# One layer-norm chain for each row tile, and one set of transposes placed earlier

### What is the reference?

```python
x = x + ga * attention(h)                    # ends in the out projection
h = _layernorm(x, axis=-1) * (1 + cb) + sb   # second layer norm
inter = (h @ gate.T) * (h @ up.T)            # ternary weights
x = x + gb * (inter @ down.T)
```

### Which lines change?

VectorE treated tiles 0 and 1 as a pair, with one root chain for both, and tiles 2 and 3 alone. Now each of the four tiles has a chain of its own; the count of links in the semaphore chain grows with it from 48 to 60. In TensorE's stream, the transposes of tile 0 now stand ahead of the first half of the out projection of tile 3 and no longer behind it.

```diff
-    N_CHAIN_A, N_CHAIN_C = 50, 48
+    N_CHAIN_A, N_CHAIN_C = 50, 60
...
                 out_rows(2, range(G))
+                rows_t(0)
                 out_rows(3, range(G // 2))
-                rows_t(0)
                 rows_t(1)
                 out_rows(3, range(G // 2, G))
                 rows_t(2)
...
-                for ts in ((0, 1), (2,), (3,)):
+                for ts in ((0,), (1,), (2,), (3,)):
                     w = len(ts)
```

### Where does the old version spend its time?

How to read it: one execution, slowest core, us unless ns; L and a number is a source line. 1 busy time by engine, 2 the same in 40 slices (tenths; PEclk the granted TensorE clock), 3 DMA queues, 4 the chain that set the end, 5 groups by cost and what they waited for, 6 DMA issues and landing times.

```text
span 1165.5 us, 22669 instructions
## 1 busy us (share of the span) xinstructions
PE 1098.3 (94%) x6662; PEld 832.5 (71%) x6662; DVE 782.6 (67%) x2548; ACT 638.3 (55%) x1672; POOL 185.9 (16%) x422
## 2 busy tenths in 40 slices
PE   7769999998999999999898999999899999999897
PEld 1647777765877787774786887875687787875585
DVE  3768888756557888856445888875535888874522
ACT  0538887753224878762322787872423778783321
POOL 0021212101013222201003222200101322210101
PEclk9769999999999999999999999999899999999999
DMA  8911211201001000001001000000100100000000
GB/s 346 303 57 39 78 38 38 77 1 46 1 1 46 2 0 0 1 1 43 4 1 45 5 1 0 0 2 1 46 1 1 47 1 0 0 1 1 1 1 37
DMA packets 15751, 38.19 MB, mean 33 GB/s; under 512 B 2389, under 2 KB 4949, under 8 KB 14581
## 3 DMA queue, kind: packets, MB, share of 16 engines
q1 hardware_dynamic: 15672, 37.24, 9.2%
HBM read 32.99 MB, written 4.24 MB: 32 GB/s over the span
## 4 chain that ended last, share of the span: by engine, by line
PE 84%; DVE 5%; issue 2%; ACT 2%; POOL 0%; POOLq 0%; DVEq 0%; ACTq 0%
PE ps L1005 13%; PE ps L923 12%; PE ps L910 10%; PE ps L855 8%; PE ps L828 7%; PE ps L856 7%; PE ps L857 7%; PE ps L975 6%; PE ps L1026 6%; PE ps L839 4%; PE ps L294 2%; PE ps L938 1%; PE ps L948 1%; DVE ut_sb L1157 1%; PE ps L985 1%
## 5 line engine op out<-in xcount | busy, mean ns | idle before, releaser
L745 ACT ACTIVATE pr<-pr,stat 128x512 f32<-128x512 f32 (+3 forms) x512 | 281.5, 551 | 69.0 <-DVE stat L1103 69.0
L1097 DVE CUSTOM_DVE_ANT_0 pr<-ps,mask 128x512 f32<-128x512 f32 (+3 forms) x512 | 239.0, 489 | 53.5 <-PE ps L857 31.8
L855 PE MATMUL ps<-k_hi,q_hi 96*128 96x512 f32 (+3 forms) x512 | 187.4, 366 | 7.0 <-issue 3.6
L923 PE MATMUL ps<-ident,pr 128*128 128x128 f32 x1280 | 163.6, 275 | 2.8 <-ACT pr L745 2.8
L856 PE MATMUL ps<-k_lo,q_hi 96*128 96x512 f32 (+3 forms) x512 | 165.3, 323 | 0.0
L857 PE MATMUL ps<-k_hi,q_lo 96*128 96x512 f32 (+3 forms) x512 | 165.2, 323 | 0.0
L923 PEld LDWEIGHTS ps<-ident,pr 128*128 128x128 f32 x1280 | 143.5, 141 | 19.6 <-issue 16.1
L855 PEld LDWEIGHTS ps<-k_hi,q_hi 96*128 96x128 f32 x512 | 96.5, 189 | 67.5 <-issue 47.0
L760 ACT ACTIVATE pts<-ps 128x768 f32<-128x768 f32 (+1 forms) x128 | 108.6, 849 | 30.7 <-PE ps L923 30.7
L696 POOL TENSOR_TENSOR qs<-rot 128x128 f32<-128x128 f32 x128 | 58.4, 457 | 397.3 <-DVE rot L1074 397.0
L910 PE MATMUL ps<-g_sb,ut_sb 128*128 128x512 f32 x256 | 116.2, 594 | 0.0
(11 more groups left out here) (139 smaller groups left out, 1776.2 us busy)
## 6 DMA issues: line engine op xcount, KB each, us to landing
wo_g<-wo SPq DMA_DIRECT2D x8, 1024.0 KB, 4.6
x_sb<-x SPq DMA_DIRECT2D x4, 1024.0 KB, 5.7
out<-ut_sb SPq DMA_DIRECT2D x16, 256.0 KB, 2.0
gate_raw<-wg SPq DMA_DIRECT2D x1, 2752.0 KB, 23.7
up_raw<-wu SPq DMA_DIRECT2D x1, 2752.0 KB, 14.4
down_raw<-wd SPq DMA_DIRECT2D x1, 2560.0 KB, 18.4
stage<-wmod SPq DMA_DIRECT2D x2, 1024.0 KB, 6.5
stage<-wmod SPq DMA_DIRECT2D x1, 2048.0 KB, 12.2
```

What stands on the lines that cost most here:

```text
L745: m = act.activation(pp, pp, ACT.Exp, bias=stat[:, 8 + 4 * (x_ % 2) + qc:9 + 4 * (x_ % 2) + qc], scale=SCALE, accum_out=stat[:, 16 + 4 * ( ...
L855: pe.matmul(o, q_hi[0:QD, w % 2, q], k_hi[0:QD, 0:n], start=True, stop=False)
L923: m = pe.transpose(ps[:, 2 + off // 512, off % 512:off % 512 + P], pr[:, j % 2, P_OFF[qc] + kc * P:P_OFF[qc] + (kc + 1) * P], ident[:])
L1097: dve.tensor_tensor_reduce(pr[:, w % 2, P_OFF[qc]:P_OFF[qc] + n], ps[:, bank, off:off + n], mask[:, S - n:S], 1.0, NEG, ALU.add, ALU.max, ...
```

### How long did it take before?

| what | value |
|---|---|
| median of 3 runs | 1165.0 us (1164.12 to 1166.06) |
| span of the profiled execution (its time by the trace) | 1165.5 us |
| TensorE matmul busy | 1098.3 us (94%) |
| VectorE busy | 782.6 us (67%) |
| ScalarE busy | 638.3 us (55%) |
| GpSimd busy | 185.9 us (16%) |
| out projection, its share of the chain that ended last | 10% |
| mean granted TensorE clock, share of full speed | 0.973 |

### Did it help?

Change in run time: +0.43%.

The changed kernel takes 1170.92 us (median of 9 runs, 1168.0 to 1171.75); the kernel before took 1166.06 us beside it (median of 9 runs, 1164.12 to 1167.73). The ratio is 1.0043, 95% interval 1.0033 to 1.0053: the change costs about 4.9 us. The forecast was 1164.2 us, with a range of 1162.4 to 1166.6.

The account below looks back on a forecast made before the run. The prediction took TensorE to be held by VectorE. Half a microsecond of later start, 0.9 saved and some 0.3 lost at GpSimd gave 0.15 to 0.45 us per batch, 0.6 to 1.8 off 1165.0: 1164.2 us, range 1162.4 to 1166.6.

Parts of the forecast that it names:

- GpSimd's low part of tile 1: At the add of tile 3 on VectorE: GpSimd done near 1088.1, before that add; saves 0.9 us.
- its low part of tile 0: GpSimd's subtraction near 1082.85 to 1084.1 meets VectorE's add of tile 2 for some 0.3 us, handed on by the serial chain.
- tile 3 would end 0.15 us earlier: End of VectorE's work on tile 3 in a batch: near 1094.0, 0.15 us earlier, at best 0.45.
- The sentence on the other side: GpSimd's parts meet full adds or normalizations in VectorE's unbroken chain: 0.9 us per batch net, 1168.6 us; slower by over 0.2%: 0.12.
- VectorE would set the start of tile 3: Four VectorE chains in a row, 5.28 us each, start tile 3 at 1088.4, half a microsecond later, instead of TensorE.
- the prediction's 1072.54 to 1093.75: VectorE's four serial chains: tile 0 starts at 1072.54 as before, tile 3 would end at 1093.75, before GpSimd's effects.
- The times of GpSimd's work: Tile 0's low part near 1082.85 to 1084.1, tile 1's done near 1088.1, with tile 0's transposes about 3.5 us earlier.

### Why was the prediction wrong?

**The main cause.** The change makes VectorE's layer norm an unbroken run, and GpSimd's three subtractions (the low parts of tiles 0 to 2, 1.27 to 1.38 us each) then fall on VectorE operations that read two tensors from SBUF, the memory that holds the kernel's tensors. Each subtraction holds the next such operation. In the last batch an add takes 1.04 us for 0.69, one Newton operation of tile 2 1.13 us for 0.16 and one of tile 3 1.23 us for 0.16, together 2.4 us. (Newton operations are the last nine of the twelve in a root chain, each on one number per row.) The kernel before lost only 0.9 us in that way. With GpSimd's subtractions out of the seam, the changed kernel took 1162.24 us and the kernel before 1161.3, beside 1164.78 us of the unaltered kernel before: of the loss of 4.9 us, 0.9 was left.

**The step that failed.** The prediction said that GpSimd's low part of tile 1 would be done before the add of tile 3, and that its low part of tile 0 would cost "some 0.3 us" at the add of tile 2; tile 3 would end 0.15 us earlier. The add was held for 0.35, as said. But the collisions were sought only at adds and normalizations, the wide operations, and the low part of tile 2 was not followed at all. The small Newton operations were left out, and the low parts of tiles 1 and 2 both fell on one: 0.97 and 1.07 us in the last batch. Put into the prediction's sum, these two holds turn 0.15 us earlier into 1.9 us later for each batch; 1.95 were measured. The sentence on the other side (0.9 us a batch from "full adds or normalizations", 1168.6 us) had the mechanism and the direction, but the wrong operations and too small a price.

**What could mislead.** In the kernel before, the low part of tile 2 runs over small operations that are not held. VectorE of the kernel before:

```profile
...
1091.10 0.18 DVE L1165 BATCH_NORM_AGGREGATE small_c<-small_c 128x2 f32<-128x6 f32 x1
1091.32 0.15 DVE L256 TENSOR_SCALAR small_c<-small_c 128x1 f32<-128x1 f32 x1
...
1091.88 0.16 DVE L263 TENSOR_TENSOR small_c<-small_c 128x1 f32<-128x1 f32 x1
...
```

and GpSimd's part over them:

```profile
...
1090.62 1.28 POOL L628 TENSOR_TENSOR h_lo<-h,h_hi 128x512 fp32r<-128x512 f32 x1 [0.94 <-ACT h_hi L784]
```

The operations at 1091.10 and 1091.32 have one tensor input. The first with two inputs starts at 1091.88, 0.02 us before GpSimd ends. It was not smallness that spared them, for in the changed kernel small operations with two inputs were held (1.13 and 1.23 us). With the Newton operations written with one tensor input, none was held any more (0.21 us each during GpSimd's work), though that form costs 0.05 us more for each operation and the kernel stayed at 1171.8 us.

The Trainium skill, page "SBUF — State Buffer", section "Who interferes with whom", states this: a VectorE instruction with two SBUF inputs contends with a GpSimd instruction that reads SBUF, the one that issues second is fully blocked until the first is done, and an instruction with at most one SBUF input outside the two-port modes is not. The traces here agree for one-column operations: one that began 0.16 us after GpSimd took 1.13 us, and one-input operations of the same width kept 0.15 and 0.21 us. For a wide operation they show a little less than a full block: the held add ended 0.54 us after GpSimd, where it takes 0.69 alone.

**What was right.** The prediction said that VectorE would set the start of tile 3 instead of TensorE, at 5.28 us for each tile: with GpSimd out of the way tile 3 was done 21.19 us after tile 0's gate product (VectorE's first operation on a tile), and the prediction's 1072.54 to 1093.75 is 21.21. Against the kernel before without GpSimd's work (20.77) that is 0.4 us a batch lost to the serial chain. So of the 1.95 us by which tile 3 is later in the last batch, 1.5 are GpSimd's holds (2.4 against 0.9) and 0.4 the longer serial run. The times of GpSimd's work were right too: its low part of tile 0 was forecast to begin 10.31 us after tile 0's gate product and that of tile 1 to end 15.56 us after it, and 10.40 and 15.48 were measured.

**The two parts of the change.** Moving the transposes alone left tile 3 even (21.54 against 21.64 us) and took 1166.62 us, 1.8 us above before. The four chains alone took 1174.26 us: with the transposes of tile 0 at the old place, two subtractions fall into the root of tile 2 and one into that of tile 3. By time the chains alone are 9.3 us above before and the whole change 4.9, so the move takes back part of what the chains cost: 4.4 us by these medians, 2.5 us if the difference in tile 3 in the last batch (24.21 against 23.59 us after tile 0's gate product) is taken four times. With the move alone, VectorE still waits 1.58 us for TensorE ahead of tile 3, so that a hold of 0.74 us in tile 2 costs tile 3 nothing; with four chains there is no such wait.

**Where the rest went.** The four seams together are 7.9 us longer, the span of the trace only 4.4 and the median 4.9. For the four chains alone the two agree better (10.2 us in the seams, 9.3 by the medians). Of the 3.5 us by which the whole change's traces disagree, 1.4 lie ahead of the first seam, where all kernels do the same and their traces differ by up to 1.5 us. About 1.7 may lie in TensorE's granted clock: by an estimate, in the 10 us behind each seam the changed kernel loses 7.9 us to the lower of the clock's two levels (1.2 GHz) and the kernel before 9.6. Why it loses less is not shown. The kernel before also took 1166.06 us beside the changed kernel and 1164.78 and 1164.99 us in the two other sets of runs, so the cost of the change is uncertain by about 1 us.

### What carries over to other kernels?

When a chain of small dependent VectorE operations comes onto the critical path, list each of its operations by the number of tensors that it reads from SBUF, and lay GpSimd's work over it: a one-column operation with two such inputs can wait for nearly a whole GpSimd instruction (1.23 us under one of 1.28). An idle gap in VectorE can be what GpSimd's work fits into; filling the gap brings the holds onto the path. And when an edit removes a cost but the time does not move, read the trace before giving up the theory: here the one-input form of the Newton operations cost as much as the holds it removed.

### What did the runs show of the hardware?

- A held single-column operation with two inputs in SBUF lasts until GpSimd's instruction ends: such operations of 0.16 us took 0.90, 0.91, 1.11, 1.13, 1.14 and 1.23 us in the last batches, and all ended 0.01 to 0.02 us after GpSimd. A wide one (the add, 128 x 512, 0.69 us alone) ended 0.54 us after it, so it was held for less than what remained of GpSimd's instruction.
- The gate product, which reads one tensor from PSUM, the memory for TensorE's results, and one from SBUF, began 0.16 us after GpSimd's subtraction and kept its 0.68 us; the subtraction took 1.38 us there, for 1.27.
- A single-column operation with a per-partition scalar (one number for each row) in place of its second tensor takes 0.21 us for 0.16 (0.25 for 0.195 from start to start).
- The normalization (128 x 512, one tensor input and two per-partition scalars, 0.55 us) was also held when it started under GpSimd: 0.86 us, ending 0.28 us after GpSimd. So one tensor input alone does not always spare an operation.
- TensorE's granted clock in the 10 us behind a seam was 0.69 to 0.85 of full speed; TensorE had waited 3.15 us for the low part of tile 3 just before. Where the low stretch falls differs from batch to batch of the same kernel (0.69 and 0.83).
